# Involution: each tile's first kernel copied out of PSUM by ScalarE and multiplied by GpSimd

### Which function is being tuned?

```python
def _involution(x, w_reduce, w_span, gamma, beta):
    B, Ch, H, W = x.shape
    r = jnp.einsum('bchw,oc->bohw', x, w_reduce)
    ...
    r = jax.nn.relu(r)
    kern = jnp.einsum('bchw,kc->bkhw', r, w_span)
    xp = jnp.pad(x, ((0, 0), (0, 0), (1, 1), (1, 1)))
    patches = jnp.stack([xp[:, :, i:i + H, j:j + W] for i in range(K) for j in range(K)], axis=2)
    return jnp.einsum('bckhw,bkhw->bchw', patches, kern)
out = _involution(x, w_reduce, w_span, gamma, beta)
return out + out
```

### What was edited?

ScalarE copies each tile's kernel 0 (plain, round 0) from PSUM to FIRST_KERN in SBUF. GpSimd multiplies it with the image and writes PROD buffer 0; VectorE makes the other eight products. GpSimd's pairs are buffers 5+6, 1+2, 7+8 and 3+4, in place of 0+1, 5+6, 2+3 and 7+8, so that the buffer gathered alone is 0 in place of 4. The waits follow; the first gather needs the first two pairs in both versions.

```diff
--- before.py
+++ after.py
@@ -342,6 +342,7 @@
 
         c_lifted = behind_similarity(s_relu, Q * JS)
         c_begun = behind_similarity(s_clip, Q * JS)
+        i_copied, i_first = (behind_similarity(s_power[r], Q * JS) for r in range(R))
 
         def within(block):
 
@@ -2460,14 +2461,14 @@
             RR, DUMP = a.take(Q * S), a.take(Q * S)
             XP = a.take(2, PAD * PAD).rearrange("p k (a b) -> p k a b", b=PAD)
             XPX = DUMP[:, 0:2 * PAD * PAD].rearrange("p (k a b) -> p k a b", k=2, b=PAD)
-            PROD = a.take(WIN3, T)
+            PROD, FIRST_KERN = a.take(WIN3, T), a.take(T)
             TOTAL = a.take(NT)
             NEGM, SS, SD, SCALE, SHIFT, VAR, NEWT = (a.take(1) for _ in range(7))
             ROWS_T = T // IMG
             MOMENTS = 16
             PLAIN, CROSSED = (0, 1, 2, 3, 4), (5, 6, 7, 8)
             ROUNDS, ADDS, SUMS = len(PLAIN), 4, 3
-            TAKEN = (2, 4, 6, 8, 9)
+            TAKEN, OWN = (1, 3, 5, 7, 8), WIN3 - 1
             LOAD = 3 * 16
 
             def kern_bank(m, i, x):
@@ -2493,7 +2494,8 @@
                 for k in range(2):
                     load_crossed(k, k)
                 for q in range(2, Q):
-                    sp.wait_ge(i_scaled.sem, i_scaled.at((q - 1) * 2 * WIN3))
+                    sp.wait_ge(i_scaled.sem, i_scaled.at((q - 1) * 2 * OWN))
+                    sp.wait_ge(i_first.sem, i_first.at((q - 1) * 2))
                     load(q, q % 2)
                     load_crossed(q, q % 2)
 
@@ -2501,9 +2503,11 @@
                 def kern(m, i):
                     q, h = divmod(m, 2)
                     if i > 1:
-                        pe.wait_ge(i_scaled.sem, i_scaled.at(m * WIN3 + TAKEN[i - 2]))
+                        pe.wait_ge(i_scaled.sem, i_scaled.at(m * OWN + TAKEN[i - 2]))
                     elif m:
-                        pe.wait_ge(i_scaled.sem, i_scaled.at((m - 1) * WIN3 + TAKEN[i + 3]))
+                        pe.wait_ge(i_scaled.sem, i_scaled.at((m - 1) * OWN + TAKEN[i + 3]))
+                    if i == 2:
+                        pe.wait_ge(i_copied.sem, i_copied.at(m + 1))
                     if i == 0 and h == 0:
                         pe.wait_ge(b_total.sem, b_total.at(NT + 2 + q))
                     for x, taps in enumerate((PLAIN, CROSSED)):
@@ -2515,12 +2519,12 @@
                     last.then_inc(i_kern.sem, 1)
 
                 def gather(m, n):
-                    plain, crossed = ((0, 5), (4, None), (2, 7))[n]
+                    plain, crossed = ((1, 5), (0, None), (3, 7))[n]
                     if n == 0:
                         pe.wait_ge(i_added.sem, i_added.at(m * ADDS + 2))
                         pe.wait_ge(i_done.sem, i_done.at(m))
                     elif n == 1:
-                        pe.wait_ge(i_scaled.sem, i_scaled.at((m + 1) * WIN3))
+                        pe.wait_ge(i_first.sem, i_first.at(m + 1))
                     else:
                         pe.wait_ge(i_added.sem, i_added.at((m + 1) * ADDS))
                     for x, buf in enumerate((plain, crossed)):
@@ -2593,12 +2597,14 @@
                     f(RR[:, q * S:(q + 1) * S], RR[:, q * S:(q + 1) * S], ACT.Relu, bias=SHIFT, scale=SCALE)\
                         .then_inc(b_total.sem, 1)
                 act.preload_act_table(ACT.Gelu)
-                ahead("square", 0)
-                ahead("copy", 0)
-                ahead("bend", 0)
-                ahead("square", 1)
-                ahead("rows", 0)
-                ahead("copy", 1)
+                beside = {4: (("square", 0),), 5: (("copy", 0),), 6: (("bend", 0), ("square", 1)),
+                          7: (("rows", 0), ("copy", 1))}
+                for m in range(NT):
+                    act.wait_ge(i_kern.sem, i_kern.at(m * ROUNDS + 1))
+                    act.wait_ge(i_first.sem, i_first.at(m))
+                    f(FIRST_KERN, PS[:, kern_bank(m, 0, 0), :], ACT.Copy).then_inc(i_copied.sem, 1)
+                    for what, p in beside.get(m, ()):
+                        ahead(what, p)
 
                 act.wait_ge(i_done.sem, i_done.at(NT))
                 for u in range(6):
@@ -2627,12 +2633,10 @@
                 def tap(m, i, x):
                     q, h = divmod(m, 2)
                     k = q % 2
-                    if x == 0:
+                    if x == 0 or i == 0:
                         dve.wait_ge(i_kern.sem, i_kern.at(m * ROUNDS + i + 1))
-                    if m and (i, x) == (0, 0):
+                    if m and i == 0:
                         dve.wait_ge(i_summed.sem, i_summed.at(m * SUMS - 2))
-                    elif m and (i, x) == (1, 0):
-                        dve.wait_ge(i_added.sem, i_added.at(m * ADDS - 2))
                     dy, dx = divmod((CROSSED if x else PLAIN)[i], 3)
                     image = (XPX if x else XP)[:, k, h * ROWS_T + dy:h * ROWS_T + dy + ROWS_T, dx:dx + IMG]
                     v.tensor_tensor(PROD[:, x * ROUNDS + i, :].rearrange("p (a b) -> p a b", b=IMG), image,
@@ -2654,7 +2658,8 @@
                         q = m // 2
                         dve.wait_ge(i_input[q % 2].sem, i_input[q % 2].at((q // 2 + 1) * LOAD))
                     for i in range(ROUNDS):
-                        tap(m, i, 0)
+                        if i:
+                            tap(m, i, 0)
                         if i < len(CROSSED):
                             tap(m, i, 1)
                         if i == 1 and m:
@@ -2670,8 +2675,19 @@
                 pool.wait_ge(b_total.sem, b_total.at(NT + 1))
                 nc.gpsimd.memset(XPX, 0.0).then_inc(cleared.sem, 1)
                 for m in range(NT):
-                    for n, (at, taken) in enumerate(((0, 3), (5, 4), (2, 7), (7, 8))):
-                        pool.wait_ge(i_scaled.sem, i_scaled.at(m * WIN3 + taken))
+                    q, h = divmod(m, 2)
+                    if h == 0:
+                        pool.wait_ge(i_input[q % 2].sem, i_input[q % 2].at((q // 2 + 1) * LOAD))
+                    if m:
+                        pool.wait_ge(i_summed.sem, i_summed.at(m * SUMS - 1))
+                    pool.wait_ge(i_copied.sem, i_copied.at(m + 1))
+                    dy, dx = divmod(PLAIN[0], 3)
+                    nc.gpsimd.tensor_tensor(PROD[:, 0, :].rearrange("p (a b) -> p a b", b=IMG),
+                                            XP[:, q % 2, h * ROWS_T + dy:h * ROWS_T + dy + ROWS_T, dx:dx + IMG],
+                                            FIRST_KERN.rearrange("p (a b) -> p a b", b=IMG), ALU.mult)\
+                        .then_inc(i_first.sem, 1)
+                    for at, taken in ((5, 3), (1, 4), (7, 7), (3, 8)):
+                        pool.wait_ge(i_scaled.sem, i_scaled.at(m * OWN + taken))
                         nc.gpsimd.tensor_tensor(PROD[:, at, :], PROD[:, at, :], PROD[:, at + 1, :], ALU.add)\
                             .then_inc(i_added.sem, 1)
 
```

### What did one profiled run look like?

How to read it: one execution, slowest core, us unless ns; L and a number is a source line. 1 busy time by engine, 2 the same in 40 slices (tenths; PEclk the granted TensorE clock), 3 DMA queues, 4 the chain that set the end, 5 groups by cost and what they waited for, 6 DMA issues and landing times.

```text
span 1666.5 us, 41817 instructions
## 1 busy us (share of the span) xinstructions
PE 1554.1 (93%) x16780; PEld 684.9 (41%) x16780; DVE 940.8 (56%) x2223; ACT 893.8 (54%) x1262; POOL 509.8 (31%) x685
## 2 busy tenths in 40 slices
PE   6989999999999899989899988999999886999998
PEld 3543333334333333334577763333333422333332
DVE  4675545436775666540488877555452488454542
ACT  4335655555555554644577765555555600655554
POOL 0002322330000255600488862123323153232233
PEclk9999999999999999999899999999999898999999
DMA  6004233220000566348354430432422652223422
GB/s 277 26 2 102 52 88 67 52 51 39 13 1 29 131 153 147 89 162 295 125 159 154 146 129 20 86 68 53 95 59 52 51 52 51 53 58 83 90 58 71
DMA packets 99705, 145.44 MB, mean 87 GB/s; under 512 B 52024, under 2 KB 66488, under 8 KB 98448
## 3 DMA queue, kind: packets, MB, share of 16 engines
q1 hardware_dynamic: 99600, 144.13, 34.5%
HBM read 106.08 MB, written 25.44 MB: 79 GB/s over the span
## 4 chain that ended last, share of the span: by engine, by line
PE 43%; DVE 4%; issue 2%; POOL 1%; ACT 1%; DMA 1%; SPq 0%; DVEq 0%; POOLq 0%; ACTq 0%
PE PS L1039 14%; PE PS L1016 14%; PE PS L2235 4%; PE PS L2215 2%; PE PS L2513 1%; PE PS L2209 1%; PE PS L2228 1%; PE PS L981 1%; PE PS L2222 1%; PE PS L2529 1%; DVE ARENA L2638 1%; POOL ARENA L2675 1%; PE PS L398 1%; PE PS L989 1%; PE PS L408 1%
## 5 line engine op out<-in xcount | busy, mean ns | idle before, releaser
L1100 ACT ACTIVATE ARENA<-PS,W 128x1024 f32<-128x1024 f32 x384 | 408.6, 1110 | 313.5 <-PE PS L1039 215.3
L955 POOL TENSOR_TENSOR ARENA<-ARENA 128x512 f32<-128x512 f32 x168 | 213.2, 1269 | 671.7 <-DVE ARENA L1212 671.6
L1016 PE MATMUL PS<-ARENA,W 64*128 64x512 f32 x1536 | 360.3, 607 | 4.8 <-DVE ARENA L1131 2.4
L1039 PE MATMUL PS<-ARENA,W 128*64 128x512 f32 x1536 | 350.8, 599 | 2.6 <-DVE ARENA L1212 2.6
L1212 DVE SCALAR_TENSOR_TENSOR ARENA<-PS,W,ARENA 128x512 f32<-128x512 f32 x192 | 144.1, 751 | 322.6 <-PE PS L1039 291.1
L1016 PEld LDWEIGHTS PS<-ARENA,W 64*128 64x128 f32 x1536 | 140.5, 187 | 169.6 <-issue 103.8
L1039 PEld LDWEIGHTS PS<-ARENA,W 128*64 128x64 f32 x1536 | 101.8, 136 | 240.2 <-issue 232.0
L671 POOL TENSOR_TENSOR ARENA<-ARENA 128x512 f32<-128x512 f32 x56 | 73.7, 1316 | 249.8 <-DVE ARENA L803 247.3
L757 ACT ACTIVATE ARENA<-PS,W 128x1024 f32<-128x1024 f32 x64 | 67.9, 1109 | 46.2 <-PE PS L691 46.2
L2235 PE MATMUL PS<-ARENA 32*32 32x64 f32 x4224 | 77.5, 217 | 2.5 <-issue 2.5
L803 DVE SCALAR_TENSOR_TENSOR ARENA<-PS,W,ARENA 128x512 f32<-128x512 f32 x64 | 47.8, 751 | 52.7 <-PE PS L702 43.7
(11 more groups left out here) (245 smaller groups left out, 2255.7 us busy)
## 6 DMA issues: line engine op xcount, KB each, us to landing
ARENA<-scratch_g SPq DMA_DIRECT2D x48, 768.0 KB, 11.4
ARENA<-scratch_g SPq DMA_DIRECT2D x80, 256.0 KB, 5.4
ARENA<-scratch_g SPq DMA_DIRECT2D x16, 512.0 KB, 8.8
W<-w_dram SPq DMA_DIRECT2D x1, 7299.5 KB, 20.9
ARENA<-XN SPq DMA_DIRECT2D x12, 512.0 KB, 3.1
ARENA<-XN SPq DMA_DIRECT2D x24, 256.0 KB, 7.7
scratch_x<-ARENA SPq DMA_DIRECT2D x8, 512.0 KB, 4.6
scratch_b<-ARENA SPq DMA_DIRECT2D x8, 512.0 KB, 3.7
```

The costliest lines, as they stand in the source:

```text
L955: nc.gpsimd.tensor_tensor(SUM[:, k, :], SUM[:, k, :], TMP[:, e % 2, :], ALU.add)\
L1016: last = mm(PS[:, (u % UPS) * R + r, :], w(layer + "_w1", b * 128, (b + 1) * 128, half(r)), XS[half(r), t % 2, :], start=True, stop=True)
L1039: last = mm(PS[half(r), out_of(e), :], w(layer + "_w2", b * C, (b + 1) * C), H[:, u % HS, r * T:(r + 1) * T], start=part == 0, stop=part = ...
L1100: f(H[:, u % HS, :], PS[:, at:at + R, :].rearrange("p a b -> p (a b)"), ACT.Gelu, bias=w(layer + "_b1", b, b + 1)).then_inc(e_gelu.sem, 1)
```

### How long did it take before?

| what | us |
|---|---|
| time, median of 3 runs (lowest, highest) | 1672.18 (1668.78, 1672.54) |
| the profiled execution: its time, its span | 1668.37, 1666.5 |
| busy in the span: TensorE, VectorE, ScalarE, GpSimd | 1554.1, 940.8, 893.8, 509.8 |
| first tap to last tap of the involution, starts (L2638 x72) | 1329.9 to 1411.6 |
| busy between 1328 and 1418: taps (DVE) | 45.9 |
| the same: sums of pairs (POOL, L2675 x32) | 40.0 |
| the same: kernels (PE, L2513), gathers (PE, L2529) | 53.5, 31.6 |

### What happened to the run time?

Slower: a run takes 0.82% more time than it did.

The changed kernel takes 1684.72 us (median of 5, 1680.53 to 1686.36) against 1672.18 us; the ratio is 1.0082, with a 95% interval of 1.0066 to 1.0098. The change makes the program about 13 us slower.

The account below looks back on a forecast made before the run. A ring of waits, not an engine, bounds each tile: 3.75 us lost in tiles two to four, +0.65, -0.6, 0, +0.6 in the last four, some 0.3 gained in the first; +4.1, slightly more for the clock: 1676.5 us, range 1671 to 1683.

Parts of the forecast that it names:

- The main cause of the loss: First gather: pair 1+2 waits for a tap behind both additions to X; 1.25 us later, 3.75 us over tiles two to four.
- the lower clock: TensorE's longer idle before each gather may lower its granted clock and cost more; hence a forecast slightly above the +4.1 us sum.
- the last four tiles: VectorE's side work bounds much there, so the saved tap comes back: +0.65, -0.6, 0 and +0.6 us.
- What bounds a tile: In each of eight tiles a ring of waits from first gather to first gather, not an engine, sets 8.06 us.
- side work: VectorE's extra load in the last four tiles, 9.96 of 11 us busy between 1371 and 1382; tiles two to four have none.
- What it said of the fifth tile: First of the last four tiles: with the saved tap coming back, an estimated +0.65 us.
- The other side: VectorE is the real limit in more tiles; eight saved taps, 5 us, outweigh the late sum; about 1668 us; faster 0.08.

### Why was the prediction wrong?

The measured 1684.72 us lies above the range of 1671 to 1683 us; the forecast was 1676.5 us, so a loss of 4.3 us where 12.5 were measured. The main cause of the loss is the new pairing, which puts the two additions to X ahead of a sum that the first gather needs: with the new pairs alone, VectorE multiplying, the program took 1683.96 us, and with the pairs of before and GpSimd multiplying 1671.45. The prediction had this cause; it failed at two terms of its sum, the lower clock, which it priced at 0.2 us, and the last four tiles, which it put at 0.65 us together and which took 7.9 us more.

**What bounds a tile: right.** The prediction took each tile for a ring of waits from one tile's first gather to the next, and no engine for the limit. ("Ring" below means the stretch from one first gather to the next.) VectorE was relieved by 0.6 us a tile and GpSimd got a fifth operation of 1.2 us; with those two alone (GpSimd multiplying, the pairs as before) the program took 1671.45 us, a ratio of 0.9998 to the kernel before.

**The main cause of the loss: named rightly.** The new pair 1+2 belongs to the first gather, and it needs a tap that VectorE makes only behind the two additions to X. When VectorE made its two additions one tap later, the rest as changed, the program took 1675.39 us, 9.3 less than the changed kernel. The prediction gave 1.25 us a tile where there is no side work; the first two rings went from 7.97 and 8.06 to 9.19 and 9.20 us, 1.22 and 1.14 more.

**The clock: the term that was mis-sized.** The prediction knew that a longer idle time might lower TensorE's granted clock, and set 0.2 us aside for it. In the kernel before, TensorE idles 0.8 to 0.9 us ahead of a first gather, and the granted clock is 0.99 to 1.00 in the first four rings. In the changed one it idles 2.1 us, and in the third ring the clock is 0.84, that is, part of it at 1.2 GHz: 10.89 us for work that took 9.20 us in the ring before it. With matmuls of no use added to each tile (1.26 us of the idle time left) this ring took 9.19 us at 1.00, and the program 1678.39 us instead of 1684.72. So about half of the 12.5 us is the clock's: 6.3 by the medians, uncertain by about 4.

The Trainium skill (TensorE: Matmul & The Clock Gate, What's actually happening) holds that the slow clock is the default and that activity releases it; the trace agrees as far as that added matmuls alone kept 1.00.

**The last four tiles: wrong.** The prediction held that side work makes VectorE the limit there, so that the tap saved would come back, and put the four at +0.65, -0.6, 0 and +0.6 us. Between first gathers they grew by 2.4, 1.7, 1.1 and 2.6 us (from 10.56, 13.13, 12.04 and 14.35 to 12.94, 14.87, 13.18 and 16.95), and the way out of the involution by 1.5 us (from 6.99 to 8.49). What it said of the fifth tile holds as long as the clock does. The saved tap comes back: the chain of waits has one tap of 0.69 us ahead of the side work where it had two of 1.29. The additions are on the chain here too. The chain ahead of the fifth tile's first gather, before (L2638 a tap, L2675 two sums, L2529 the gather):

```profile
1366.32 0.61 DVE ARENA L2638
1367.00 2.52 POOL ARENA L2675 x2
1369.56 1.09 PE PS L2529 x8
```

And after (L2649 and L2651 the additions, L2642 the first tap of round 2, L2691 one sum, L2533 the gather):

```profile
1377.39 0.61 DVE X L2649
1378.03 0.69 DVE X L2651
1378.72 0.60 DVE ARENA L2642
1379.39 1.28 POOL ARENA L2691
1380.72 1.27 PE PS L2533 x8
```

With the matmuls of no use added, this ring took 11.24 us at 1.00, 0.7 more than before and close to the +0.65 of the prediction; without them 12.94 at 0.87. So 1.7 us of its 2.4 are the clock's. The same edit took the whole of the 9.4 us (last four tiles and way out) down to 5.9, but the second and third of these rings got no shorter by it (15.38 and 13.50 us), and what they lost is not isolated. TensorE's busy time in these tiles and the way out is 48.2 us for work that took 42.5 before. The 1.5 us on the way out are not the pairs' alone: with the pairs of before and GpSimd multiplying it took 8.46 us as well, at a granted clock of 0.76 against 0.92, in a program that lost nothing. Small VectorE instructions also stood still while GpSimd ran, about 2.3 us more than before, but nearly as much (3.2 us against 3.3) stood still in that same program (told in the last section).

**The other side**, that eight saved taps of 0.62 us would win 5 us, did not come about. They won nothing: with the pairs of before and the tap on GpSimd, the rings without side work took 8.20, 8.13 and 8.12 us against 7.97, 8.06 and 8.06; of the four rings with side work two were 0.5 us shorter and two 0.7 and 0.4 longer.

### What carries over to other kernels?

When products are paired anew, look at which producer of each pair comes last in its engine's order, and what stands ahead of it there: here one pair slipped behind two additions and took 1.2 us a tile. A wait added ahead of TensorE can have a second price, the lower clock for the work behind it: the same twelve matmul records behind a gather took 3.40 us in the changed kernel, and 1.88 where added matmuls had kept the clock at 1.00. Price the work at both levels before calling such a wait small. And taking work off an engine that is 86% busy (6.94 of 8.06 us) gave nothing where there is no side work, as the tap taken off was not on the chain of waits there.

### What did the runs show of the hardware?

The clock didn't fall with the first long idle time. Two rings of 9.2 us with 2.1 us of idle time ran at 1.00 after the change, and the third, alike in work and waits, was at 0.84. With the new pairs and VectorE making all taps it was again the third, and there the ring behind it, which has side work, ran at 1.00 again after the same 2.11 us of idle time.

Some small VectorE instructions stand still while a GpSimd instruction runs. The timeline of the changed kernel (on GpSimd L2691 is a sum of a pair and L2685 the multiplication of kernel 0; L1182 to L1184 are pieces of the next stage on VectorE):

```profile
1413.21 1.28 POOL L2691 TENSOR_TENSOR ARENA<-ARENA 128x512 f32<-128x512 f32 x1 [1.82 <-DVE ARENA L2642]
1413.25 1.27 DVE L1182 TENSOR_SCALAR ARENA<-ARENA 128x8 f32<-128x8 f32 x1
...
1414.46 1.18 POOL L2685 TENSOR_TENSOR ARENA<-ARENA 128x512 f32<-128x512 f32 x1
1414.56 1.17 DVE L1183 TENSOR_TENSOR ARENA<-ARENA 128x64 f32<-128x64 f32 x1
1415.76 0.23 DVE L1184 TENSOR_TENSOR ARENA<-ARENA 128x64 f32<-128x64 f32 x1
```

The instruction on 128x8 takes 1.27 us and the one on 128x64 takes 1.17, each until the GpSimd instruction of that moment ends; the next, with GpSimd idle, takes 0.23. There are four such cases in the changed involution (0.77, 0.84, 1.27 and 1.17 us, where 0.17 to 0.23 is usual: 3.3 us in all) and one before (1.14 us, 1.0 in excess). The taps, which have an operand in PSUM, are not held: four of them take 2.47 or 2.48 us whether or not GpSimd runs. Nor is one on 128x64 (L1163) that began at 1400.14, 0.01 us ahead of a GpSimd instruction: it took its usual 0.23 us. The Trainium skill (GPSIMD Engine Reference, Key points) names contention for SBUF between GpSimd and VectorE instructions in a 2-port mode or with two SBUF inputs; the second of the two above has two SBUF inputs, and the trace agrees. For the first, on one tile, the trace doesn't show the mode. The stalls did not decide the outcome: with the pairs of before and GpSimd multiplying, the kernel had such cases too (0.65, 1.13, 1.03 and 1.17 us) and took 1671.45 us.
